# How TensorE gets a column's keys in the down parts of the hypergraph layers: transposes of the keys, or products of ones with diagonals

### What is the reference?

```python
def _layer(x, node_idx, edge_idx, norm_n2e, norm_e2n, W_n2e, W_e2n):
    h = x @ W_n2e
    msg = norm_n2e[:, None] * h[node_idx]
    e = jax.ops.segment_sum(msg, edge_idx, num_segments=NUM_EDGES)
    e = jax.nn.relu(e)
    h2 = e @ W_e2n
    msg2 = norm_e2n[:, None] * h2[edge_idx]
    n = jax.ops.segment_sum(msg2, node_idx, num_segments=NUM_NODES)
    return (n, e)
```

### What was edited?

VectorE no longer writes the diagonal matrices of the keys, and their buffers and semaphore are gone. TensorE transposes a column of keys that is broadcast along the free dimension to 128x128, in place of multiplying a matrix of ones by the diagonal. It still waits until the comparisons of two pairs ago have read the PSUM buffer.

```diff
-        dg = [s.sb(f"dg{b}", [P, 2, P]) for b in range(2)]
...
-        s_dg = s.sem("diag_ready")
...
-                def diagonals(q):
-                    c0 = column(q)
-                    if q > 2:
-                        dve.wait_ge(s_pk, q - 2)
-                    for k in range(2):
-                        last = dve.tensor_scalar(dg[q % 2][:, k, :], S["ident"][:], S["skey"][:, c0 + k:c0 + k + 1], None, ALU.mult)
-                        yield
-                    last.then_inc(s_dg, 1)
-
...
-                    q = pair(tick, KEYS - 1)
-                    if q:
-                        parts.append(diagonals(q))
                     take_turns(parts)
...
                     q = pair(tick, KEYS - 1)
                     if q:
-                        pe.wait_ge(s_dg, q)
                         if q > 2:
                             pe.wait_ge(s_eq, q - 2)
                         for k in range(2):
-                            mm = pe.matmul(pk[q % 2][:, k, 0:P], S["ones"][:], dg[q % 2][:, k, :], start=True, stop=True)
+                            key = S["skey"][:, column(q) + k:column(q) + k + 1].to_broadcast([P, P])
+                            mm = pe.transpose(pk[q % 2][:, k, 0:P], key, S["ident"][:])
                         mm.then_inc(s_pk, 1)
```

### Where does the old version spend its time?

The page is one execution under the profiler, slowest core; times in us unless marked ns, Lnnn a source line. Parts: engine busy times, 40 slices in busy tenths (PEclk is TensorE's granted clock), DMA queues, the critical chain, the costliest instruction groups (busy, mean ns, idle before and its releaser), DMA issues. The chain is left out here.

```text
span 6468.6 us, 75458 instructions
## 1 busy us (share of the span) xinstructions
PE 4325.2 (67%) x19189; PEld 3131.7 (48%) x19189; DVE 4671.1 (72%) x15403; ACT 3126.0 (48%) x6788; POOL 3855.5 (60%) x3139
## 2 busy tenths in 40 slices
PE   2668884038886899588876667997898477790000
PEld 1257773037775677477622223555777355560000
DVE  6645454745554877599599986977888899957776
ACT  0023331013332566488655556765776377782333
POOL 4767775767886577666155524741111688747776
PEclk9689997569998899799977778998999788895555
DMA  8845545974443898799688878998998687756665
GB/s 301 311 125 78 79 75 101 388 230 77 79 78 52 288 312 302 243 326 319 222 292 295 304 264 307 399 338 300 342 347 302 213 287 275 276 213 224 236 237 199
DMA packets 616396, 1558.35 MB, mean 241 GB/s; under 512 B 126988, under 2 KB 283090, under 8 KB 599038
## 3 DMA queue, kind: packets, MB, share of 16 engines
q1 hardware_dynamic: 430270, 1159.75, 51.2%
q0 software_dynamic: 185696, 393.77, 22.6%
HBM read 794.19 MB, written 811.66 MB: 248 GB/s over the span
## 5 line engine op out<-in xcount | busy, mean ns | idle before, releaser
L859 POOL DMA_INDIRECT NS<-e_tot,e_idx x392 | 658.9, 1681 | 232.7 <-ACT e_tot L1122 91.6
L1804 POOL DMA_INDIRECT l_eg<-HBT,k_nsrc x392 | 484.4, 1236 | 352.3 <-POOLq L160 120.6
L993 DVE TENSOR_SCALAR e_eq<-e_pk,z_skey 128x128 f32<-128x128 f32 x588 | 203.6, 347 | 621.0 <-DMA NS<-e_tot,e_idx 590.4
L2410 PE MATMUL l_pm<-k_w_L3b,l_zt 128*128 128x258 f32 x1568 | 412.4, 423 | 124.3 <-ACT l_o L2469 123.8
L1257 POOL DMA_INDIRECT XH<-n_o,z_home x392 | 384.3, 980 | 165.0 <-issue 113.1
L2384 PE MATMUL l_ps<-l_a,k_ident 128*128 128x512 f32 x392 | 308.4, 879 | 227.1 <-DVE l_a L2662 215.9
L2548 ACT ACTIVATE l_a<-l_a,l_eshare 128x64 f32<-128x64 f32 (+1 forms) x980 | 280.5, 372 | 311.6 <-DVE l_eshare L2066 311.6
L2024 DVE SCALAR_TENSOR_TENSOR l_erun<-l_erun,k_same,l_eg 128x260 f32<-128x260 f32 (+2 forms) x880 | 415.4, 472 | 3.0
L2410 PEld LDWEIGHTS l_pm<-k_w_L3b,l_zt 128*128 128x128 f32 x1568 | 327.0, 214 | 186.2 <-issue 133.0
L2410 PE MATMUL l_pm<-k_w_L1b,l_zt 128*128 128x264 f32 x1568 | 380.9, 398 | 54.1 <-ACT l_o L2469 53.8
L2739 DVE BATCH_NORM_STATS2 l_bs<-l_a 128x6 f32<-128x256 f32 x1016 | 402.3, 413 | 1.3
(11 more groups left out here) (443 smaller groups left out, 13326.7 us busy)
## 6 DMA issues: line engine op xcount, KB each, us to landing
HBT<-l_o SPq DMA_DIRECT2D x196, 528.0 KB, 4.3
l_a<-HBT SPq DMA_DIRECT2D x156, 528.0 KB, 6.2
GSUMS<-l_erun SPq DMA_DIRECT2D x72, 1056.0 KB, 6.0
NS<-z_zero SPq DMA_DIRECT2D x100, 520.0 KB, 5.9
l_a<-XH SPq DMA_DIRECT2D x98, 528.0 KB, 6.1
HA<-n_o SPq DMA_DIRECT2D x98, 528.0 KB, 4.5
l_a<-HA SPq DMA_DIRECT2D x98, 528.0 KB, 6.3
X<-l_z SPq DMA_DIRECT2D x98, 520.0 KB, 7.7
```

The source lines that it names most:

```text
L859: pool.indirect_dma_start(out=nodes, out_offset=bass.IndirectOffsetOnAxis(ap=idx[q % DEEP][:, k:k + 1], axis=0), in_=tot[q % 2][:, k, :], ...
L1804: pool.indirect_dma_start(out=self.g[b % self.ng][:, k, :], out_offset=None, in_=self.table, in_offset=bass.IndirectOffsetOnAxis(ap=self.i ...
L2410: last = pe.matmul(self.pm[h][:, i, 0:self.wc], zt[:, k, h * (J // 2) + i, :], self.weight[:, k, 0:self.wc], start=k == 0, stop=k == KC - 1)
```

### How fast was the old version?

| | before |
|---|---|
| time, median of 3 | 6476.59 us |
| the profiled execution | its span is 6468.6 us |
| down part, first layer | about 400 to 1085 us of the span |
| down part, second layer | about 1400 to 2095 us of the span |
| busy in 500 to 600 us | TensorE 85.96, VectorE 50.78, ScalarE 35.18, GpSimd 78.04 us |
| busy in 1700 to 1800 us | TensorE 86.45, VectorE 50.39, ScalarE 38.20, GpSimd 81.00 us |
| granted TensorE clock in both | 1.00 of full speed |
| share of the DMA engines in both | 0.52 and 0.48 |

### Did it help?

The kernel now needs 0.75% less time.

The kernel takes 6418.47 us (median of four runs, 6417.21 to 6426.21) against 6472.01 us before: a ratio of 0.9925, 95% interval 0.9914 to 0.9937, or 53.5 us less. The profiled execution's span goes from 6468.6 to 6415.5 us.

A forecast was written before the change was run, and what follows sets the result against it. A GpSimd loop of two scatter-adds per pair was taken to bound the down parts; 0.21 us less in each of 196 pairs gave 41 us, the ramps 1 or 2 us more at most, hence 6435 us, range 6415 to 6466.

The forecast's parts named there:

- a GpSimd loop sets the pace, and not TensorE at 85% busy: Down parts: GpSimd's two scatter-adds per pair set the 6.82 us turn; TensorE, busy some 85%, is a turn ahead.
- the diagonals stretch that issue by 0.20 us: Down parts, a pair's first scatter-add on GpSimd: 1.83 us with a diagonal product running inside it, 1.60 us without diagonals.
- The further 0.05 us for the gap ahead of the issue: Down parts, GpSimd ahead of a pair's first scatter-add: diagonals perhaps lengthen that gap by 0.05 us.
- TensorE's gain becomes idle time: Down parts, TensorE: its cheaper work, 0.4 us less per turn, is outside the loop and saves no time there.
- the scatter-add's term: Both layers' 196 pairs: 0.14 to 0.25 us saved each, 27 to 49 us; taken as 0.21 us, 41 us.
- the transposes take 0.30 us: TensorE in the down parts: two transposes of about 0.30 us replace fp32 products that took 0.71 us.
- The rival, half a clock for TensorE: Down parts: TensorE sometimes granted half its clock, a tenth of pairs costing 88 us, giving 6520 us; slower had chance 0.05.

### Why was the prediction right, and where it was short?

The prediction was 6435 us, a gain of 41 us; measured were 53.5 us. The main cause of the outcome is VectorE's order in each tick. Once the adds had landed, it ran a comparison, a diagonal product and then a fill product (the scalar_tensor_tensor that fills the rows of a hyperedge with its result), and GpSimd's first scatter-add of the pair began 0.12 to 0.14 us (medians) after the fill product did, while it ran. A scatter-add that begins so ends 1.45 to 1.49 us after the fill product ends. Without the diagonal product the fill product starts 0.19 us earlier, and the scatter-add takes 1.62 us in place of 1.81 to 1.83 us. It is in the loop that sets the pace of the down parts, and over both of them the first scatter-adds took 313.8 us in place of 347.1 us.

Two runs show that the diagonals' place is the cause. With the diagonals put back unread, the first scatter-add took 1.81 us in the first layer and 1.77 us in the second, and the kernel was only 19 us faster than the kernel before on the same chip (ratio 0.9972). With the same products at the end of VectorE's tick it took 1.62 us, and the whole gain was there (0.9917, where the change alone had 0.9921 on the same chip). That it is the fill product which holds the scatter-add is read from the timelines of all eight profiled executions: of the 904 first scatter-adds that began 0.07 to 0.33 us after a fill product did, 902 ended 1.45 us (first layer) or 1.49 us (second) after it ended, within 0.02 us, with diagonals and without. No run moved the fill product alone.

- **That a GpSimd loop sets the pace, and not TensorE at 85% busy: right.** A turn is the two scatter-adds, 2.4 us until they have landed, and 0.65 to 0.7 us to the next. When the first became 0.20 us shorter (medians), the median turn without a load fell by 0.22 us in the first layer and 0.21 us in the second; the rest is a landing that comes a little earlier.
- **That the diagonals stretch that issue by 0.20 us: right in size, short in mechanism.** The prediction read it from the last pairs of a layer and took it for a product running inside the issue. The stretch comes from the first product, ahead of the issue, which delays the fill product; the second, inside it, plays no part. At 0.20 us in each of 196 pairs it was 39 us. The median scatter-add did become 0.20 us shorter, but with the pairs at the start and end of each layer the sum is 33.3 us. The further 0.05 us for the gap ahead of the issue, of which the sum took 0.01 us, is not the diagonals' either: from the landing to the issue it is 0.65 us before and after in the first layer, and 0.68 and 0.70 us in the second.
- **That TensorE's gain becomes idle time: wrong.** This is the step that failed. TensorE was not in the loop, but it sets when the next sums are loaded. Freed from waiting for the diagonals of the same tick, it transposed the sums 0.7 to 1.0 us earlier against the landing, and the 0.5 MB load of every second turn went out ahead of the landing and not just behind the new scatter-add. Turns with a load had been 0.25 us (first layer) and 0.08 us (second) longer than the others; after they are equal. From the second scatter-adds to the next pairs it took 598.7 us in place of 621.2 us, so this missing term is 22.5 us, less 7.8 us for longer gaps between a pair's two scatter-adds. With only the diagonals made a tick earlier, and TensorE's products as they were, the kernel was 14.5 us faster than the kernel before beside it (ratio 0.9979), and 19 us faster with the diagonals put back unread and the transposes in. That the gain came within 13 us of the prediction is in part luck: the scatter-add's term was 8 us too large, and a gain of 22.5 us and a loss of 7.8 us were missing, besides 4.9 us outside of the down parts.
- **That the transposes take 0.30 us: mis-sized.** They take 0.38 us, against 0.71 us for the products. It changes nothing, since TensorE still idles in the turn.
- **The rival, half a clock for TensorE: did not come.** The granted clock is 0.98 to 1.00 in the steady stretches of both down parts after, and TensorE stays 85% busy, since the turn shrank with its work:

```profile
600.00:700.00 100.00, 86.62 (x429) 73.74 (x429) 46.99 (x242) 36.22 (x75) 79.77 (x62) 1.00 0.53 84
...
1700.00:1800.00 100.00, 84.97 (x423) 72.63 (x422) 46.81 (x243) 40.10 (x92) 80.27 (x61) 1.00 0.50 81
```

(Stretch, its length, then busy us and instructions of TensorE, its weight loads, VectorE, ScalarE and GpSimd, the granted clock, DMA share, GB/s.)

How much of the release of TensorE lies in the place of the load is not settled. Of the 22.5 us, 17.7 us are in turns with a load. Putting the load back behind the scatter-add, with all else as after the change, made its turns 0.12 to 0.13 us longer and brought back 9.0 us. The other 13.5 us have no run of their own, and part of them may be a difference of chips: where both ran on one chip, the release was worth 14.5 to 19 us of time, gaps included.

### What carries over to other kernels?

An engine that is far from the limit can still be in the loop, by what it holds up on another: compare the length of the same instruction where the neighbour works with that where it doesn't, as at the end of a pipelined phase, where its stages run out one by one. Then look not only at what runs inside the long instruction, but at what is under way on the neighbour when it begins, and sort all its executions by that distance: two instructions that always keep the same distance can't be told apart in one kernel. Work that disturbs need not be removed, only moved: the same products at another place of the tick cost nothing. And before an idle engine's gain is written off, ask which transfer its earlier work releases, and what that transfer meets.

### What did the runs show of the hardware that was not expected?

- The stretch of an indirect transfer's issue by VectorE is all or nothing, and is settled when the issue begins. If a fill product (a scalar_tensor_tensor of 128x256, fp32, with two matrices as operands, both in SBUF) is under way and began 0.07 us or more before, the issue ends 1.45 us (first layer) or 1.49 us (second) after the fill product does, up to 1.90 us long. If the fill product starts 0.03 to 0.07 us before the issue, the issue takes 1.57 us (first layer), and the fill product 0.505 us in place of 0.477 us. With VectorE idle the issue takes 1.55 us.
- The Trainium skill, page "SBUF — State Buffer", section "Who interferes with whom", says that a VectorE instruction with two inputs in SBUF contends with a GpSimd instruction that reads SBUF, and that for the ports which the two share, the one that issues first gets them for the whole instruction, while the other blocks. The runs fit it: a fixed time from the fill product's end to the issue's end where the fill product is first, and none of it where the issue is. All fill products of a down part are of one length, so that the wait lasts until the end is not shown by itself, and no run shows which ports it is.
- Which of a pair's scatter-adds is touched depends on what it meets. The second mostly meets no fill product at its start and takes 1.57 to 1.58 us, even with two diagonal products that start 0.3 to 0.4 us into it. Seven second scatter-adds, in three kernels, did begin behind a fill product: they took 1.66 to 1.84 us, each ending 1.45 us after it.
- In the kernels that load the sums ahead of the landing there are six gaps between a pair's two scatter-adds, three in each layer, 185 us apart. They last 1.4 to 1.8 us after the change and 0.9 to 1.4 us with diagonal products ahead of the fill product, in place of 0.3 us; the kernel before and the one with late loads have none. One of them:

```profile
1545.81 1.61 POOL L857 DMA_INDIRECT NS<-e_tot,e_idx  x1 [0.30 <-issue]
1549.18 1.57 POOL L857 DMA_INDIRECT NS<-e_tot,e_idx  x1 [1.76 <-issue]
```

  What GpSimd waits for there stays open. It is 8 us that the change gives back. The seven second scatter-adds that were stretched all follow such a gap.
